# Bias and the pairs' sums of rows moved from GpSimd to VectorE, f32 query rows to ScalarE, engine orders planned anew

### Which function is being tuned?

```python
# x (4, 1024, 2048), ctx (4, 64, 2048), weight (2048, 2048), bias (2048,), all f32
def xattn(query, key):
    a = jnp.einsum('bqd,bkd->bqk', query, key)
    return jnp.einsum('bqk,bkd->bqd', jax.nn.softmax(a, axis=-1), key)

def ffn(x, weight, bias):
    W = jnp.mean(jnp.abs(weight), axis=1, keepdims=True) * jnp.sign(weight)
    return jnp.einsum('bsi,oi->bso', x, W) + bias

x = x + jnp.tanh(g_xattn[0]) * xattn(layernorm(x), ctx)
x = x + jnp.tanh(g_ffn[0]) * ffn(layernorm(x), weight, bias)
```

### What was edited?

Four kinds of sum and the bias add are issued by VectorE instead of GpSimd, on the same tiles. For tiles from 4 on, the f32 query rows are written by ScalarE, which then makes the high part from them; before, VectorE wrote them and ScalarE computed the high part a second time from `xr`. GpSimd keeps the small scale operations and the two set-up products `t1` and `n4`. All five lists of calls, and the order in which row blocks pass through `natural`, are written anew.

```diff
+        ROWS_DVE = 4
...
@@ GpSimd to VectorE
-                pool.wait_ge(xn2_set, u + 1)
...
-                nc.gpsimd.tensor_tensor(xr[:, r, :], xr[:, r, :], bias_b[:, :], ALU.add).then_inc(x1b_set, 1)
...
+            def add_bias(u):
+                dve.wait_ge(xn2_set, u + 1)
...
+                nc.vector.tensor_tensor(xr[:, r, :], xr[:, r, :], bias_b[:, :], ALU.add).then_inc(x1b_set, 1)
+
+            def make_s3(p):
+                dve.wait_ge(xn2_set, PLAIN + 2 * p + 2)
+                dve.wait_ge(low_set, nat("A11", p) + 1)
+                nc.vector.tensor_tensor(rows_a("S3"), rows_a("A11"), xn_b[:, half(0)], ALU.subtract).then_inc(s_set, 1)
+
+            def make_s1(p):
+                dve.wait_ge(s_set, 4 * p + 1)
+                nc.vector.tensor_tensor(rows_a("S1"), xn_b[:, half(0)], rows_a("A22"), ALU.add).then_inc(s_set, 1)
...
@@ ScalarE
             def direct_high_q(u, h):
...
-                direct_high("q", u, h, r1, nm1)
+                if u < ROWS_DVE:
+                    direct_high("q", u, h, r1, nm1)
+                else:
+                    act.wait_ge(low_set, nat("q", u, 0) + 1 if h else nat("q", u - 1, 1) + 1)
+                    nc.scalar.activation(xn_q[:, :], xr[:, u % RX, half(h)], ACT.Identity, bias=nm1[:, :],
+                                         scale=r1[:, :]).then_inc(xn1_set, 1)
+                    act.wait_ge(xn1_set, 2 * u + h + 1)
+                    high("q", u, h, xn_q[:, :])
...
@@ VectorE
             def ln1_mean(u):
                 dve.wait_ge(x_in[u % RX], 16 * (u // RX + 1))
+                if u > 0:
+                    dve.wait_ge(mv1_set, u)
...
             def low_q(u, h):
-                rows_q(u, h)
+                if u < ROWS_DVE:
+                    rows_q(u, h)
                 dve.wait_ge(xn1_set, 2 * u + h + 1)
                 low("q", u, h, xn_q[:, :])
...
@@ one of the lists: row blocks of a regular pair
-    REGULAR = [("S1", 0, 0), ("A22", 0, 0), ("q", 0, 0), ("q", 0, 1), ("S4", 0, 0), ("q", 1, 0), ("q", 1, 1),
-               ("A11", 1, 0), ("S3", 1, 0), ("S2", 1, 0), ("A12", 1, 0)]
+    REGULAR = [("S1", 0, 0), ("A22", 0, 0), ("q", 0, 0), ("q", 0, 1), ("S4", 0, 0), ("A11", 1, 0), ("q", 1, 0),
+               ("q", 1, 1), ("A12", 1, 0), ("S3", 1, 0), ("S2", 1, 0)]
```

More of the change, by code:

```diff
@@ L524, in _ @@
                     turn_a(p, "A22")
+                    load_x(f + 1)
                     turn_a(p, "S4")
+                    turn_q(f, 0)
+                    turn_q(f, 1)
+                    turn_a(p + 1, "A11")
+                    turn_keys(KEYS_PERIOD[p])
+                    turn_a(p + 1, "A12")
+                    store(f - 4)
+                    turn_a(p + 1, "S3")
+                    load_x(f + 2)
+                elif p - 1 in KEYS_PERIOD:
+                    turn_q(f - 1, 0)
+                    turn_a(p, "S2")
+                    turn_q(f - 1, 1)
+                    store(f - 5)
+                    turn_a(p, "S1")
                     load_x(f + 1)
+                    turn_q(f, 0)
                     turn_q(f, 1)
-                    turn_q(f, 0)
-                    turn_keys(KEYS_PERIOD[p])
+                    turn_a(p, "A22")
+                    turn_a(p, "S4")
+                    turn_q(f + 1, 0)
+                    turn_q(f + 1, 1)
                     turn_a(p + 1, "A11")
@@ L563, in _ @@
                     turn_a(p, "S4")
+                    if p + 2 in KEYS_PERIOD:
+                        load_keys(KEYS_PERIOD[p + 2])
+                    if more:
+                        turn_a(p + 1, "A11")
                     if later:
@@ L567, in _ @@
                     if more:
[L568 to L571, removed]
+                        turn_a(p + 1, "A12")
                         store(f - 4)
                         turn_a(p + 1, "S3")
-                        turn_a(p + 1, "A12")
                     if f + 2 < NT:
@@ L790, in _ @@
                     if later:
-                        rstd1(f)
+                        mean_1(f + 1)
+                    if more:
+                        scale2(f - 1)
+                    if later:
+                        rstd1(f + 1)
                     if p + 1 in KEYS_PERIOD:
                         reduce_keys(KEYS_PERIOD[p + 1])
-                    if later:
-                        mean_1(f + 1)
-                        rstd1(f + 1)
-                    if more:
-                        scale2(f - 1)
-                        make_s3(p + 1)
-                        make_s1(p + 1)
-                        make_s2(p + 1)
-                        make_s4(p + 1)
-                        add_bias(f - 2)
-                        add_bias(f - 1)
         @engines.scalar
@@ L982, in _ @@
-            direct_high_x1(0, 0)
+            direct_high_x1(0, 1)
+            sum_abs(4)
+            take_x1(0, 0)
             sign(5)
             direct_high_q(3, 0)
-            sum_abs(4)
-            take_x1(0, 0)
-            direct_high_x1(0, 1)
             direct_high_q(3, 1)
+            take_x1(0, 1)
+            exp(2)
+            normalise2(1)
+            high_x1(1, 0)
+            copy_pt(2)
             take_w(4)
             sign(6)
+            high_x1(1, 1)
+            sum_rows1(4)
@@ L1103, in _ @@
             square_rows1(11)
+            normalise2(8)
             direct_high_q(11, 0)
-            normalise2(8)
+            exp(10)
+            snapshot(1, 1)
+            copy_third(1, 0)
             direct_high_q(11, 1)
+            normalise2(9)
             copy_third(1, 1)
-            normalise2(9)
             high_a(2, "A11")
-            exp(10)
+            copy_pt(10)
             high_a(2, "S3")
-            copy_pt(10)
+            high_a(2, "A12")
+            high_a(2, "S2")
@@ L1149, in _ @@
                     sum_rows1(f)
+                    copy_first(p, 0)
+                    high_a(p, "S1")
+                    square_rows1(f)
+                    direct_high_q(f, 0)
+                    direct_high_q(f, 1)
+                    copy_first(p, 1)
+                    exp(f - 1)
+                    copy_pt(f - 1)
+                    high_a(p, "A22")
+                    normalise2(f - 2)
+                    sum_rows1(f + 1)
+                    snapshot(p, 0)
+                    square_rows1(f + 1)
+                    copy_third(p, 0)
+                    high_a(p, "S4")
+                    direct_high_q(f + 1, 0)
+                    exp(f)
+                    snapshot(p, 1)
+                    copy_third(p, 1)
+                    direct_high_q(f + 1, 1)
+                    normalise2(f - 1)
+                    high_a(p + 1, "A11")
+                    copy_pt(f)
+                    high_a(p + 1, "S3")
+                    high_a(p + 1, "A12")
+                    exp(f + 1)
+                    high_a(p + 1, "S2")
+                    copy_pt(f + 1)
+                else:
+                    high_a(p, "S1")
                     high_a(p, "A22")
                     copy_first(p, 0)
-                    square_rows1(f)
+                    if later:
+                        sum_rows1(f)
+                        square_rows1(f)
+                        direct_high_q(f, 0)
                     copy_first(p, 1)
-                    direct_high_q(f, 0)
-                    direct_high_q(f, 1)
-                    exp(f - 1)
-                    copy_pt(f - 1)
-                    sum_rows1(f + 1)
-                    high_a(p, "S1")
-                    square_rows1(f + 1)
-                    high_a(p, "S4")
+                    if more:
+                        normalise2(f - 2)
+                    if later:
+                        direct_high_q(f, 1)
+                        sum_rows1(f + 1)
+                    high_a(p, "S4")
+                    if later:
+                        square_rows1(f + 1)
+                    if more:
+                        normalise2(f - 1)
+                        high_a(p + 1, "A11")
                     snapshot(p, 0)
@@ L1201, in _ @@
                         direct_high_q(f + 1, 1)
-                    copy_third(p, 1)
                     if more:
-                        normalise2(f - 1)
-                    if later:
-                        exp(f)
-                    if more:
-                        high_a(p + 1, "A11")
+                        high_a(p + 1, "A12")
                     if later:
@@ L1449, in make_t3 @@
                                         saturate=False).then_inc(t3_set, 1)
+            ln1_mean(0)
             copy_ident()
-            ln1_mean(0)
             key_max(0)
             key_scales(0)
+            ln1_mean(1)
+            low_keys(0)
             low_q(0, 0)
-            gate_scale(0)
-            low_keys(0)
-            take_q(0, 0)
-            low_q(0, 1)
-            take_keys(0)
-            ln1_mean(1)
-            take_q(0, 1)
-            take_keys(1)
-            low_q(1, 0)
-            ln1_mean(2)
-            low_q(1, 1)
```

(223 more changed lines are left out.)

680 lines of the change are left out of this document (284 added, 396 removed), and 16 rows, old and new, of tables (NAT, TURNS).

### What did one profiled run look like?

One profiled execution on the slowest core, in us unless ns is written; L12 is line 12 of the kernel. 1 busy time (PEld: TensorE's weight loads), 2 busy tenths in 40 slices (PEclk: granted clock), 3 DMA queues, 4 the chain that ended last, 5 costly groups with the idle time before them and its releaser, 6 DMA issues. The chain is left out here.

```text
span 1069.7 us, 14506 instructions
## 1 busy us (share of the span) xinstructions
PE 962.0 (90%) x5329; PEld 473.1 (44%) x5329; DVE 919.8 (86%) x1191; ACT 503.8 (47%) x563; POOL 459.9 (43%) x360
## 2 busy tenths in 40 slices
PE   2678989994988899979989999979989999999998
PEld 2444544451444345443445445443445445454443
DVE  6989979899989989868888989869888989898774
ACT  4997850541645363443636363543636364542220
POOL 1115434645252543536542453536541453645340
PEclk9679989998999999989999999989999999999999
DMA  9877644764786688947887698956887596966363
GB/s 324 235 207 230 145 105 78 212 138 118 128 212 146 133 209 181 232 79 167 172 220 150 134 221 178 229 87 152 182 212 161 125 231 138 221 134 138 79 138 98
DMA packets 365141, 178.67 MB, mean 167 GB/s; under 512 B 353424, under 2 KB 353424, under 8 KB 354448
## 3 DMA queue, kind: packets, MB, share of 16 engines
q1 hardware_dynamic: 365072, 177.76, 70.9%
HBM read 55.58 MB, written 33.55 MB: 83 GB/s over the span
## 5 line engine op out<-in xcount | busy, mean ns | idle before, releaser
L1918 PE MATMUL y_ps<-wsign,ring_a 128*128 128x512 fp8e4 x1792 | 409.4, 383 | 6.5 <-DVE snap_a L1340 6.3
L1918 PEld LDWEIGHTS y_ps<-wsign,ring_a 128*128 128x128 f16 x1792 | 175.3, 99 | 222.2 <-issue 13.3
L1918 PE MATMUL y_ps<-spare,ring_a 128*128 128x512 fp8e4 x896 | 204.7, 383 | 16.2 <-ACT snap_b L950 16.2
L642 POOL TENSOR_TENSOR xr<-xr,bias_b 128x2048 f32<-128x2048 f32 x32 | 151.0, 4731 | 7.0 <-ACT xn_b L862 4.4
L1918 PEld LDWEIGHTS y_ps<-spare,ring_a 128*128 128x128 f16 x896 | 87.7, 99 | 123.3 <-issue 22.5
L1309 DVE SCALAR_TENSOR_TENSOR xr<-c_ps,coef,xr 128x512 f32<-128x512 f32 x128 | 95.6, 746 | 43.0 <-PE c_ps L1866 42.0
L1234 DVE TENSOR_TENSOR natural<-xn_a,natural 128x1024 f16<-128x1024 f32 x78 | 94.3, 1220 | 26.1 <-ACT natural L825 25.9
L825 ACT ACTIVATE natural<-xn_a 128x1024 f16<-128x1024 f32 x76 | 78.8, 1051 | 46.8 <-POOL xn_a L660 20.6
L1918 PE MATMUL y_ps<-sg,ring_a 128*128 128x512 fp8e4 x448 | 99.4, 379 | 0.0
L1866 PE MATMUL c_ps<-kd,pt 128*128 128x512 f16 x256 | 79.9, 395 | 21.6 <-DVE xr L1309 17.2
L830 ACT ACTIVATE natural<-xr,nm,r 128x1024 f16<-128x1024 f32 x66 | 80.4, 1236 | 30.8 <-POOL nm L634 18.2
(11 more groups left out here) (114 smaller groups left out, 1238.9 us busy)
## 6 DMA issues: line engine op xcount, KB each, us to landing
xr<-in_x_dram SPq DMA_DIRECT2D x32, 1024.0 KB, 5.8
out_dram<-xr SPq DMA_DIRECT2D x30, 1024.0 KB, 4.7
spare<-n_L_ffn_weight_real_dram SPq DMA_DIRECT2D x8, 1024.0 KB, 6.1
ctx_f<-in_ctx_dram SPq DMA_DIRECT2D x8, 512.0 KB, 6.7
xr<-n_L_ffn_weight_real_dram SPq DMA_DIRECT2D x4, 1024.0 KB, 6.2
ctx_f<-n_L_ffn_weight_real_dram SPq DMA_DIRECT2D x4, 1024.0 KB, 6.8
out_dram<-xr SPq DMA_DIRECT2D x8, 256.0 KB, 2.2
ring_a<-natural SPq DMA_TRANSPOSE x102, 4.5
```

What stands on the lines that cost most here:

```text
L642: nc.gpsimd.tensor_tensor(xr[:, r, :], xr[:, r, :], bias_b[:, :], ALU.add).then_inc(x1b_set, 1)
L1918: last = nc.tensor.matmul(y_ps[:, BANKS[j] + n, :], ring_a[:, slot_a(p, j), part, k, :], RIGHT[j][:, k, chunk(n)], start=(first and k == 0 ...
```

### How long did it take before?

| | before |
|---|---|
| median of 3 runs | 1073.44 us (1071.01 to 1074.39) |
| profiled execution, its own time | 1071.58 us |
| span of the profile | 1069.7 us |
| TensorE busy, granted clock | 962.0 us (90%), 0.963 |
| VectorE busy | 919.8 us (86%) |
| ScalarE busy | 503.8 us (47%) |
| GpSimd busy | 459.9 us (43%) |
| GpSimd: bias, 32 adds of 128x2048 | 151.0 us |
| GpSimd: S1 to S4, 56 sums of 128x1024 | 37.4 + 33.6 + 33.0 + 32.8 us |
| TensorE busy, 0 to 100 us / 200 to 300 us / 700 to 800 us | 60.08 / 84.81 / 89.01 us |
| TensorE busy, 800 to 900 us / 900 to 1000 us | 99.52 / 98.58 us |
| DMA, mean rate | 167 GB/s |

### What did the forecast say?

TensorE bounds the late part; elsewhere what counts is how soon VectorE feeds it. VectorE's 95 us more work was to be mostly offset by 110 to 120 us of stalls; about 15 us of TensorE gain gave 1058 us, range 1036 to 1088.

### Did it help?

New time over old: 0.960, so faster.

| | before | after |
|---|---|---|
| median of 4 runs | 1072.46 us (1071.01 to 1074.39) | 1029.65 us (1025.94 to 1032.42) |
| span of the profile | 1069.7 us | 1029.6 us |
| TensorE busy, granted clock | 962.0 us, 0.963 | 954.1 us, 0.970 |
| TensorE idle (span less busy) | 107.7 us | 75.5 us |
| VectorE / ScalarE / GpSimd busy | 919.8 / 503.8 / 459.9 us | 875.0 / 564.7 / 180.0 us |

The time fell to 0.960 of before (95% interval 0.956 to 0.964), by 42.8 us. Of the 40.1 us that the two spans differ, 32.2 us are TensorE idle time and 7.9 us busy time, at a higher granted clock.

A forecast was written before the change was run, and what follows sets the result against it.

The forecast's parts named there:

- 95 us of work net: VectorE: 56 sums (68 us) and 32 bias adds (74 us) come, 56 query-row writes (47 us) go.
- 110 to 120 us: VectorE: stalls while GpSimd works, put at this size, including 34 us in row adds and 25 us in probability scaling.
- The price of an add: VectorE: a bias add takes 2.3 us instead of GpSimd's 4.7, a sum half its time (1.21 us undisturbed).
- the last term: TensorE after the first 100 us: about 15 us gained from 67 us of idle time and the clock lost behind it.
- the saturated stretches: Late part, TensorE 99.52 of 100 us busy from 800 to 900 us: claimed to gain nothing.
- The way in which it could have gone wrong: Single query buffer: ScalarE and VectorE wait on each other, PSUM copies come late; about 1095 us; slower overall given 0.28.
- small scale operations on GpSimd wait behind a denser VectorE: GpSimd: its small scale operations queue behind VectorE work, part of the about 1095 us case; slower overall given 0.28.

### Why the direction was right and the size wrong

**The main cause.** TensorE waited less at the places where GpSimd had held up the work ahead of it; this took the move of the adds and the new lists together. The kernel went from 1072.46 to 1029.65 us, and the spans of the two profiles differ by 40.1 us. Of these, 21.6 us lie in the two pairs ahead of a change of keys, where a query tile's mean had stood behind some 16 us of a reduction in GpSimd's list; 11.3 us lie up to the end of pair 0, where a split of probabilities on VectorE lasted as long as GpSimd's large operations beside it; 3.8 us lie in pair 1. That GpSimd's adds hold VectorE up is shown by two runs of the changed kernel with idle work on GpSimd whose results no engine waits for: with adds VectorE's own adds into the rows average 875 instead of 692 ns and the time is 1143.34 us (a queue on GpSimd has a share in that which was not separated); with memsets, which read nothing, they stay at 692 ns and the time is 1036.55 us. Over the whole kernel VectorE had 139 us of stalls less, but the regular pairs in which TensorE was idle for under 1 us gained at most 1 us from that.

**What was right.** The forecast said that VectorE takes on 95 us of work net and gets most of it back, since its operations stall less. In numbers: 68.2 us of sums and 72.7 us of bias adds came, 46.9 us of query rows went (53.3 to 6.4), so 919.8 us should have become 1013.8 us. Measured were 875.0 us, 138.8 us of stalls less; 110 to 120 us were put down, so the mechanism was right and its size some 20 us too small. The price of an add was right too: 2272 ns for a bias add against an estimated 2.3 us.

**The step that failed.** It was the last term: of some 67 us of TensorE idle time after the first 100 us, and the clock lost behind it, about 15 us were counted on. After 100 us idle time fell from 67.8 to 35.9 us, by 31.9 us, and TensorE's busy time by 7.9 us over the span with the granted clock up from 0.963 to 0.970: 40 us in place of 15. The term had no rows of its own; it was a share of a total. The lengths of the pairs show what it should have been made of:

- The two pairs ahead of a change of keys took 67.4 and 66.9 us and now take 56.4 and 56.3, 21.6 us less together. In them GpSimd reduces the keys over the partitions, which in the first of them costs it 8.47 us ahead of the 0.46 us instruction and 7.16 us behind it. A query tile's mean and scale stood behind that, ScalarE's squares behind these, a copy out of PSUM behind the squares, and TensorE waited 6.5 and 5.5 us, with a granted clock of 0.95 in these pairs. The prediction looked at GpSimd only as a source of stalls and didn't look for these idle stretches of its own.
- One split of probabilities before pair 0 ran into GpSimd's 7.46 us product and then into a bias add; it made TensorE wait 11.2 us. Pair 0 now ends 11.3 us earlier, and with the adds put back on GpSimd in the new lists the stretch from the plain tiles to the end of pair 0 was again as long as before (75.4 us, against 64.3 in the changed kernel and 74.5 before).
- That the saturated stretches would gain nothing was right: pairs 11 to 13 took 154.0 us before and 154.4 us after.

**Was the reduction's place alone worth the 21.6 us?** No. Moved later in the kernel before, with the sums still on GpSimd, it shortened these two pairs by 7.8 and 7.6 us and lengthened the next two by 13.7 and 12.2 us; the time was 1079.16 us. Moved back early in the changed kernel it lengthened the two pairs by 2.6 and 3.0 us (1034.72 us), about a quarter of the 21.6 us. Taking the adds off GpSimd alone doesn't bring the rest either: with bias and sums on VectorE and the lists otherwise old (1106.91 us), the two pairs took 69.5 and 69.8 us, 7 to 9 us more than the regular pairs of that run, with the same chain from the reduction to TensorE. With the query rows moved to ScalarE as well (1135.16 us) it was 71.1 and 71.0 us against 61.9. So most of the 21.6 us came with the new lists of the other engines, in which TensorE waited 1.9 us for the copy even with the reduction early; which of their moves did it was not tried.

**The orders and the placement only work together.** The new orders with bias and sums back on GpSimd, put there, and the query rows still on ScalarE took 1153.44 us; the new placement in the old orders, with the moved calls put in by hand, 1135.16 us. Both are slower than the kernel before, and the difference of either to the changed kernel (124 and 106 us) is far over the gain of both (43 us). A lost order is a large loss, which says nothing of what the order earns; the shares of the two parts can't be told apart from these runs. The hand-made insertion need not be the best order for the new placement either, and how near one could come to 1029.65 us with small edits of the old lists wasn't tried.

**The way in which it could have gone wrong was real.** It was said that ScalarE and VectorE would wait on each other over the single query buffer, for about 1095 us. In the old orders the runs point to it: with bias and sums moved the kernel took 1106.91 us, with the query rows moved as well 1135.16 us, and VectorE's wait for high parts rose from 29.6 to 83.3 us. In the new orders it is worked around: the same wait is 18.5 us, and the query rows on ScalarE are worth 25.5 us there (1055.17 us with them back on VectorE, whose busy time is then 932.3 us). That small scale operations on GpSimd wait behind a denser VectorE hardly showed: the first of each group rose from 624 to 1027 ns, others became shorter, and the eight groups together went from 139 to 144 us, on an engine that is now 17% busy.

### What carries over to other kernels?

Before pricing a move from GpSimd to VectorE, sum what GpSimd's reads cost VectorE by comparing each VectorE group's mean with its undisturbed duration. Here VectorE's busy time fell by 139 us more than the moved work accounts for, as much as the work that came (141 us). Then cut the timeline by stages of equal work and look at the slow ones: what they lose over the regular stage is what a change can win, and a share of the total idle time is not an estimate. In a kernel whose engines each run a fixed list, judge a placement only with an order made for it: here the new placement in the old lists was 63 us slower than the start, and the new lists with the adds back on GpSimd 81 us slower, both with calls put in by hand.

### What did the runs show of the hardware that was not expected?

A reduction over partitions on GpSimd that lasts 0.4 to 1.3 us stopped that engine for 5.6 to 8.5 us ahead of it in all ten kernels, at each of its three calls and not the first alone. Where GpSimd had work at hand, it stopped for 6.8 to 9.1 us more before the next operation, so some 13 to 16 us a call; memsets that followed the reduction started at once, and the second stop (7.1 us) then came behind them. The hold-up of VectorE lasted for a whole instruction of GpSimd where it was read: a VectorE operation of 64 columns took 7.36 us because it began 0.15 us after a GpSimd product. A GpSimd memset doesn't do that: VectorE's adds stayed at 692 ns in the kernel with 832 of them, 29 adds that overlapped with one among them, and averaged 875 ns in the kernel with GpSimd adds of 512 elements.
